# Routing a mixture of experts from unnormalised rows: centred router weights, earlier transposes, norms on another engine

## The diff under test

- Sequence 0 to 5 and text tiles 0 and 1 (eight tiles) are transposed as they are in `H`, in PE's iteration of sequence 6 (`h_transpose`, four groups of four, in bank bO0); the other three tiles later, also from `H`.
- The router's weights are multiplied with the norm's weights at the start (`flc` is a transposed copy of them, a new load of 192 single values), and the mean of each column is subtracted from them in sequence 6 (`centred_router`), with the sums made by PE beside the vocabulary mean. The logits then lack the row's positive scale, which the expert's choice doesn't need; `exponents` puts it in before the exponential.
- The vocabulary mean is summed and projected in bank bO0 and the additions of cN to the A tiles go from GpSimd to VectorE (two instructions of four tiles). `wte_mean` stands one score round later in PE's queue.
- Norms: one group of nine slots. The centred rows of these nine are made by ScalarE together with the base rows, behind `routed(0)`; those of the last two slots stay on VectorE. The norm's weights are no longer in the payload: the block loop multiplies them in when VectorE copies the transposed rows, and the rows that aren't kept get them in four more multiplications.
- GpSimd's scatters wait slot by slot; the powers of the last two groups stand between scatters (after slots 0 and 4). `place` does the block table's comparison after the positions, and one of its operations moves into `keep`. In the last sequence's projection PE waits for each part of the copies by itself, and the warm-up products are 3, 10 and 34 in place of 12 and 28.

The diff, cut to its core:

```diff
-GROUPS = [(0, 8), (8, 9), (9, 10), (10, 11)]
+GROUPS = [(0, 9), (9, 10), (10, 11)]
...
             pool.wait_ge(zero_done, 16 * (XROWS // (ZB * T)))
-            for B, (k0, k1) in enumerate(STAGE):
-                pool.wait_ge(pos_ready, B + 1)
-                pool.wait_ge(base_ready, k1)
-                for j in range(k0, k1):
-                    scatter(j)
+            n0 = STAGE[0][1]
+            pool.wait_ge(pos_ready, 1)
+            pool.wait_ge(rp_ready, 1)
+            for j in range(n0):
+                pool.wait_ge(cen_ready, j + 1)
+                pool.wait_ge(base_ready, j + 1)
+                scatter(j)
+                if j == 0:
+                    ffn_rsqrt(1)
+                elif j == 4:
+                    ffn_rsqrt(2)
+            pool.wait_ge(pos_ready, 2)
+            pool.wait_ge(rp_ready, 2)
+            for j in range(n0, SLOTS):
+                pool.wait_ge(norm_ready, j - n0 + 1)
+                pool.wait_ge(base_ready, j + 1)
+                scatter(j)
...
-            def bases(g):
+            def bases(g, k0=None, k1=None):
                 act.wait_ge(basepar_ready, g + 1)
-                for k in range(*GROUPS[g]):
+                lo, hi = GROUPS[g]
+                for k in range(lo if k0 is None else k0, hi if k1 is None else k1):
+                    if g == 0:
+                        nc.scalar.activation(norm[:, k, :], H[:, ORD[k], :], ACT.Identity, bias=nmc[:, k:k + 1],
+                                             scale=rsq[:, 1, k:k + 1]).then_inc(cen_ready, 1)
                     nc.scalar.activation(base[:, k, :], H[:, ORD[k], :], ACT.Identity, bias=nmb[:, k:k + 1],
                                          scale=rsq1[:, k:k + 1]).then_inc(base_ready, 1)
...
             t_copy(LAST, 4)
             nt_slot(5, 8, bS[0])
+            bases(0, 0, 2)
             lx_exp(0)
+            bases(0, 2, 4)
             o_copy(LAST, 3)
-            bases(0)
+            bases(0, 4)
...
+            def centred_router():
+                dve.wait_ge(avg_sum, 1)
+                link(nc.vector.scalar_tensor_tensor(wr_sb[:, :, :], bO[0][0:EC, 2:2 + EXP].unsqueeze(1).to_broadcast([EC, 2, EXP]),
+                                                    -1.0 / EMB, wr_sb[:, :, :], ALU.mult, ALU.add))
...
+                nc.vector.tensor_scalar(cN[:, :], bO[0][:, 0:EMB], cst[:, C_NA:C_NA + 1], -1.0, ALU.mult, ALU.mult)
+                nc.vector.tensor_copy(cS[:, :], bO[0][:, 0:EMB]).then_inc(c_used, 1)
+                dve.wait_ge(c_used, 1)
+                for q in range(2):
+                    rows4 = H[:, 4 * q:4 * q + 4, :]
+                    nc.vector.tensor_tensor(rows4, rows4, cN[:, :].unsqueeze(1).to_broadcast([128, 4, EMB]), ALU.add).then_inc(hc_ready, 1)
...
             residual_b(1)
+            row_max(LAST, 0)
+            centred_router()
             mean()
-            row_max(LAST, 0)
-            mean_rows()
-            dve.wait_ge(ohz_ready, 3)
-            row_stats(KB[0], KB[1] + 1)
             t_low(b, 3)
             row_factor(LAST, 0)
+            mean_rows()
             t_low(b, 4)
-            dve.wait_ge(hc_ready, 1)
-            row_stats(0, 3)
+            dve.wait_ge(ohz_ready, 3)
+            mean_text()
             row_max(LAST, 1)
-            row_stats(3, 6)
+            row_stats(0, 4)
             e_copy(b, 3)
             row_factor(LAST, 1)
-            variance(0)
             value_low(LAST)
+            row_stats(4, 8)
             row_max(LAST, 2)
             row_factor(LAST, 2)
-            row_scales(0)
-            centre(0, 4)
             residual(b)
-            dve.wait_ge(j_used, LAST)
-            row_stats(8, 9)
-            variance(1)
             t_low(LAST, 0)
             t_low(LAST, 1)
             row_max(LAST, 3)
             row_max(LAST, 4)
-            centre(4, 8)
+            dve.wait_ge(j_used, LAST)
+            row_stats(8, 9)
             row_factor(LAST, 3)
             row_factor(LAST, 4)
-            weighted(0)
             e_copy(LAST, 0)
             t_low(LAST, 2)
+            variance(0)
             e_copy(LAST, 1)
-            norms(1)
             e_copy(LAST, 2)
+            t_low(LAST, 3)
+            t_low(LAST, 4)
+            row_scales(0)
+            base_factors(0)
...
             routed(0)
+            exponents(0)
+            keep(0)
+            probability(0)
+            place(0)
+            e_copy(LAST, 3)
             residual(LAST)
             dve.wait_ge(j_used, NBATCH)
             row_stats(9, 10)
-            variance(2)
-            keep(0)
-            e_copy(LAST, 3)
-            norms(2)
-            place(0)
+            variance(1)
+            norms(1)
             residual_b(2)
             row_stats(10, 11)
-            variance(3)
-            norms(3)
+            variance(2)
             routed(1)
+            norms(2)
+            exponents(1)
             keep(1)
+            probability(1)
             place(1)
...
             dve.wait_ge(base_ready, SLOTS)
+            for j0, j1 in ((0, 6), (6, 8), (8, 10), (10, 11)):
+                n, b0 = j1 - j0, ORD[j0]
+                last = nc.vector.tensor_tensor(drow[:, b0:b0 + n, :], norm[:, j0:j1, :],
+                                               flnb[:, :].unsqueeze(1).to_broadcast([128, n, EMB]), ALU.mult)
+            link(last)
...
-                nc.vector.tensor_copy(xT, bT[1][0:EC, 0:2 * T].rearrange("p (k n) -> p k n", k=2)).then_inc(xT_ready, 1)
+                nc.vector.tensor_tensor(xT, bT[1][0:EC, 0:2 * T].rearrange("p (k n) -> p k n", k=2),
+                                        flc[:, :].unsqueeze(2).to_broadcast([EC, 2, T]), ALU.mult).then_inc(xT_ready, 1)
...
+            def h_transpose(n):
+                pe.wait_ge(hc_ready, 1 if n < 2 else 3)
+                if n:
+                    pe.wait_ge(nT_ready, n)
+                else:
+                    pe.wait_ge(c_used, 1)
+                j0, k = n // 2 * 4, n % 2
+                for j in range(4):
+                    last = nc.tensor.transpose(bO[0][0:EC, j * 128:(j + 1) * 128], H[:, ORD[j0 + j], k * EC:(k + 1) * EC], ident)
+                last.then_inc(nT_sum, 1)
...
                 if final:
                     project_b(0)
                     project_b(1)
-                    wte_mean()
                 pe.wait_ge(t_used, t_before(b, "z") + 1)
                 score(b + 1, 0)
                 p_transpose(b, 3)
                 if final:
+                    wte_mean()
+                project(b, 0, 4)
+                if final:
                     mean_projected()
-                    pe.wait_ge(c_used, 1)
-                    pe.wait_ge(jb_used, 2)
-                project(b, 0, 4)
                 p_transpose(b, 4)
                 score(b + 1, 1)
+                if final:
+                    h_transpose(0)
+                    pe.wait_ge(jb_used, 2)
                 value(b, 3)
+                if final:
+                    h_transpose(1)
                 project(b, 4, 10)
+                if final:
+                    h_transpose(2)
                 score(b + 1, 2)
+                if final:
+                    h_transpose(3)
                 project(b, 10, WCH)
...
             start(LAST)
+            pe.wait_ge(nT_ready, 4)
             value(LAST, 0)
             p_transpose(LAST, 2)
+            pe.wait_ge(exp_ready, SPR * LAST + 4)
+            logits(0, 4, 2)
             value(LAST, 1)
+            logits(4, 8, 4)
             value(LAST, 2)
             pe.wait_ge(exp_ready, SPR * NBATCH)
-            pe.wait_ge(norm_ready, 1)
-            n_transpose(0, 4, 0, bS[0])
-            pe.wait_ge(o_used, 4 * LAST + 3)
-            n_transpose(0, 4, 1, bO[0])
+            pe.wait_ge(j_used, LAST)
+            slot_transpose(8, bS[0])
             p_transpose(LAST, 3)
+            p_transpose(LAST, 4)
             project(LAST, 0, 4)
...
-            project(LAST, 8, 12)
-            logits(4, 8, 4)
             logits(8, 9, 5)
-            project(LAST, 12, WCH)
-            value(LAST, 3)
+            project(LAST, 4, 12)
...
+            value(LAST, 3)
             pe.wait_ge(t_used, TPB * NBATCH)
             pe.wait_ge(tl_used, 5 * NBATCH)
             expert_rank(0)
+            project(LAST, 12, WCH)
+            project_b(2, 0, 9)
+            pe.wait_ge(j_used, NBATCH)
+            slot_transpose(9, bS[0])
             project_b(2, 9, WCH)
-            pe.wait_ge(norm_ready, 3)
-            slot_transpose(9, bS[0])
             logits(9, 10, 6)
-            pe.wait_ge(norm_ready, 4)
+            pe.wait_ge(jb_used, 3)
             slot_transpose(10, bO[1])
             logits(10, 11, 7)
+            stay_warm(bJ, 3)
...
-            stay_warm(bJ, 12)
+            stay_warm(bJ, 10)
...
-            stay_warm(bJ, 28)
+            stay_warm(bJ, 34)
```

More of the change, by code:

```diff
@@ L463, in _ @@
             normalise(LAST, range(3, SPR))
-            for g in range(1, len(GROUPS)):
-                ffn_rsqrt(g)
```

(41 more changed lines are left out.)

121 lines of the change are left out of this document (50 added, 71 removed).

## The computation

```
x = (h - mean(h)) / sqrt(var(h) + 1e-5)                     # layer norm, no weights
normed = x * rsqrt(mean(x^2) + 1e-6) * ln_w                 # RMS norm
logits = normed @ w_router                                  # 16 experts
expert = argmax(logits); router_prob = max(softmax(logits))
priority = running count of the rows of an expert in a sequence, kept if <= 64
y = relu(normed @ wi[expert]) @ wo[expert]                  # 192 -> 768 -> 192
out = h + x + router_prob * (y if kept else normed)
```

## Where the time went without the edit

| | us |
|---|---|
| median of three runs | 404.13 |
| lowest and highest | 402.66, 408.88 |
| the profiled execution, its own time | 407.17 |
| its span, first to last instruction | 405.4 |

### Profiler output for the unedited kernel

One profiled execution on the slowest core, in us unless ns is written; L12 is line 12 of the kernel. 1 busy time (PEld: TensorE's weight loads), 2 busy tenths in 40 slices (PEclk: granted clock), 3 DMA queues, 4 the chain that ended last, 5 costly groups with the idle time before them and its releaser, 6 DMA issues.

```text
span 405.4 us, 6821 instructions
## 1 busy us (share of the span) xinstructions
PE 351.3 (87%) x2349; PEld 318.5 (79%) x2349; DVE 227.6 (56%) x566; ACT 122.4 (30%) x424; POOL 172.8 (43%) x183
## 2 busy tenths in 40 slices
PE   6987699999898998989988697898469599999992
PEld 2866599897897988979978696897225599999992
DVE  3278368686685786867888869534660112222221
ACT  1065254537434463445420244313100011111110
POOL 3065653954837639467360453100647401111121
PEclk9699889999999999999999998898768869999998
DMA  7599999797997998989799970000231349999930
GB/s 216 188 389 303 212 207 263 156 196 221 190 219 214 193 262 159 206 229 200 160 281 249 242 176 0 2 1 2 94 128 30 84 148 285 274 277 284 277 100 16
DMA packets 19968, 74.29 MB, mean 183 GB/s; under 512 B 3180, under 2 KB 8813, under 8 KB 18666
## 3 DMA queue, kind: packets, MB, share of 16 engines
q0 software_dynamic: 7344, 30.57, 37.3%
q1 hardware_dynamic: 9898, 40.40, 33.2%
q10 hardware_dynamic: 2704, 3.04, 2.5%
HBM read 66.12 MB, written 9.25 MB: 186 GB/s over the span
## 4 chain that ended last, share of the span: by engine, by line
PE 32%; issue 22%; DVE 17%; POOL 15%; DMA 6%; ACT 3%; another core or an unknown queue 3%; POOLq 1%; DVEq 0%; SPq 0%; ACTq 0%
PE bO L1136 13%; PE bE L1136 9%; POOL AwA L389 5%; PE bS L1136 5%; DMA wbuf<-in_wte 4%; POOL PA L415 3%; POOL wbuf L400 3%; DVE wx L806 2%; POOL AwB L389 2%; DMA AwA<-in_patches 2%; ACT PA L538 2%; PE bJ L1136 1%; DVE H L896 1%; DVE negmax L749 1%
## 5 line engine op out<-in xcount | busy, mean ns | idle before, releaser
L538 ACT ACTIVATE PA<-bS,negmax 128x128 f32<-128x128 f32 x96 | 34.0, 366 | 95.0 <-DVE negmax L749 95.0
L389 POOL TENSOR_TENSOR AwA<-zT,w 96x512 f32<-96x512 f32 x45 | 53.4, 1517 | 3.3 <-ACT zT L520 3.3
L1136 PE MATMUL bJ<-wo_sb,oTA 128*128 128x192 f32 x288 | 52.3, 332 | 0.9 <-DVE cN L894 0.9
L1136 PEld LDWEIGHTS bS<-zT,AwA 96*128 96x128 f32 x384 | 48.4, 198 | 1.2
L1136 PE MATMUL bO<-PA,wx 96*128 96x112 f32 x384 | 48.1, 285 | 1.0 <-DVE PA L1110 0.5
L1136 PEld LDWEIGHTS bO<-PA,wx 96*128 96x128 f32 x384 | 47.6, 201 | 1.5 <-DVE PA L1110 0.8
L1136 PE MATMUL bS<-zT,AwA 96*128 96x128 f32 x384 | 48.4, 281 | 0.0
L1136 PEld LDWEIGHTS bJ<-wo_sb,oTA 128*128 128x128 f32 x288 | 47.3, 194 | 1.2 <-DVE cN L894 1.2
L415 POOL TENSOR_TENSOR PA<-PA,rn 128x512 f32<-128x512 f32 x24 | 25.5, 1064 | 47.3 <-DVE rn L761 47.2
L474 POOL DMA_INDIRECT out<-PA,yrow x16 | 15.0, 940 | 66.9 <-DVE PA L1125 62.7
L1136 PE MATMUL bE<-wx,AwA 128*112 128x192 f32 x192 | 36.1, 339 | 4.2 <-issue 2.5
(11 more groups left out here) (244 smaller groups left out, 706.3 us busy)
## 6 DMA issues: line engine op xcount, KB each, us to landing
wbuf<-in_wte POOLq DMA_DIRECT2D x20, 1344.0 KB, 12.8
wx<-in_wi SPq DMA_DIRECT2D x16, 576.0 KB, 7.1
wx<-in_wo SPq DMA_DIRECT2D x16, 576.0 KB
wx<-in_wte SPq DMA_DIRECT2D x6, 1344.0 KB, 8.4
dispatched<-zeros SPq DMA_DIRECT2D x7, 675.5 KB, 10.3
wbuf<-in_wte SPq DMA_DIRECT2D x2, 1344.0 KB, 11.4
AwA<-dispatched ACTq DMA_DIRECT2D x14, 168.9 KB
wo_sb<-in_wo_attn SPq DMA_DIRECT2D x1, 1728.0 KB, 6.7
```

The source lines that it names most:

```text
L389: nc.gpsimd.tensor_tensor(o, zT[:, k, ss].unsqueeze(1).to_broadcast(list(o.shape)), w2[:, k, hs].unsqueeze(2).to_broadcast(list(o.shape)), ...
L538: last = nc.scalar.activation(PA[:, h, :], bank[:, j * SA:(j + 1) * SA], ACT.Exp, bias=negmax[:, h:h + 1], accum_out=lsum[:, h:h + 1])
L1136: return nc.tensor.matmul(o, l, r, start=start, stop=stop, skip_group_check=True)
```

## On the chip

The kernel now needs 5.2% less time.

| | before | after |
|---|---|---|
| median of the runs compared, us | 406.5 (402.7 to 413.4, 10 runs) | 383.97 (382.8 to 384.6, 10 runs) |
| ratio | 1 | 0.948, 95% interval 0.945 to 0.951 |
| profiled execution, us | 407.17 | 385.64 |
| its span, us | 405.4 | 383.8 |

What follows compares the result with a forecast made beforehand. A chain of waits bounds the kernel, from when the logits exist through routing, block table and PE's warm-up. The terms bring the first block 10.5 us earlier; off the median of 404.13 that gives 393.6 us, range 385 to 402.

Steps and rivals of the forecast that it cites:

- The mean: Vocabulary mean's addition moved from POOL to DVE: batch 6's B values start at 229.2 us, 2.8 earlier.
- Routing of stage 0: From stage 0's logits at 257.0 to its positions at 266.9 instead of 284.33; norms on ScalarE cost nothing.
- Batch 6's tail: From batch 6's B values to the last batch's first value product: that product at 244.1 us, 4.1 earlier.
- Last batch to the logits: From the last batch's first value product to stage 0's logits: 12.9 us (11.1 to 14.2) instead of 21.1.
- The last text group: Last text group's projection to stage 1's logits: projection takes 8 us, logits at 277.3, 12.4 earlier.
- Routing of stage 1: From stage 1's logits to its positions: 7.9 us instead of 6.6, positions at 285.2, 11.2 earlier.
- Table and warm-up: Block table at 286.4 to 288.8, then 34 warm-up products, 11.0 us: first block's transpose at 299.5, 10.5 earlier.
- Blocks: First two expert blocks take what they took; if late by POOL's direct stores, they end 9.9 us earlier.
- The signs of being wrong that I named: Last batch's values waiting for DVE, second positions after 289, scatters waiting for ScalarE, first two blocks over 20 us.
- Rival (a): More comes back: PE at full clock in warm-up and second block, 387.1 us, 381 if first block shrinks; chance 0.17.
- (b): PE's answers come late while POOL sends descriptors: three more late by 2.45, 401.0 us, no change; chance 0.20.
- (c): Slower: waits drop PE's clock on some 27 us of path work, up to 420.6 us; chance 0.07.

Runs made afterwards that it cites:

- the pair of holds: Kernel after with TensorE held some 3.4 us ahead of the last batch's values: 395.0 us when idle, 388.1 us when filled with sixteen products.
- The three parts that were undone: Kernel after with, one per run: the mean's add back on GpSimd, 389.9 us; nine centrings on VectorE, 386.7; transposes back in the last batch, 391.7.
- the first run: Kernel after with the eight tiles' mean added by GpSimd in one instruction instead of by VectorE in two: 389.9 us.
- the third: Kernel after with sixteen transposes and their copies back in the last batch, and the projection products back ahead of the logits: 391.7 us.

## Looking back

### Why the prediction was right in direction and short in size

- **The mean, Routing of stage 0.** Right within 0.5 us in length (positions 9.5 behind the logits, 9.9 forecast); the norms on ScalarE cost nothing. The two adds took 2.18 where 1.75 was taken from one instruction of as many columns; that GpSimd's normalise, allowed for in the 229.2, did not get in between made up for it.
- **Batch 6's tail, Last batch to the logits.** Mechanism right, terms too small: 13.7 instead of 14.9, and 11.1 (242.48 to 253.62) where 12.9 was taken from bounds of 11.1 to 14.2. The low bound had the clock restored in full, and that is what happened (1.00 from 240 to 259); the pair of holds shows what a gap there would cost.
- **The last text group, Routing of stage 1.** 8.2 instead of 9.9: both halves of the projection at full clock, 6.3 where 8 was taken from 6.8 to 10.1. Stage 1 took 7.4 of 7.9.
- **Table and warm-up.** 11.2 from the second positions to the first transpose, 14.3 forecast. The table's answer was prompt, the lower bound, 1.2 below the middle; the warm-up products took 0.27 (9.19 by 34), priced at 0.323 from a row of mixed clock.
- **Blocks.** "The first two take what they took" failed: 17.2 instead of 19.9, as less of the second block ran at half clock: its first product took 2.93 instead of 5.46, its second (4.15) is still at half clock. That their lateness hangs on the direct stores held, and was worth more than the text made of it: 8.5 us lie there still.

The step that failed is how the clock was priced. In three terms (batch 6's tail, the last batch, the last text group) I took a middle between half-clock and full-clock rows, as if each gap were judged alone, and for the warm-up and the second block I kept the clock of the kernel before. With the gaps closed the three went to their low ends or below together, and the other two part of the way. The prompt table answer is not the clock's. The signs of being wrong that I named did not come: all four watched for a slower result. Rival (a) has the mechanism, and its price for warm-up and second block alone, 387.1, was still too small, as it left out the terms ahead. Rivals (b) and (c) did not come: no answer was late ahead of the blocks, and no half clock shows from 230 to 271.

The three parts that were undone cost 5.9, 2.7 and 7.3, together some 16 of the 22.5 between the medians, though the first run adds a wait and the third undoes two parts. The scatters slot by slot, the later block comparison and the new numbers of warm-up products were not undone by themselves.

### What to carry to other kernels

Where TensorE's timeline has gaps of 2 to 4 us with half clock behind them in a chain of small stages, price a change that closes them with the clock restored in all these stages together, not stage by stage. Read the clock behind each gap first, as not every gap costs it (2.71 did not here). Independent products belong behind the product that another engine is about to read, so that they fill its time. When the first steps of a phase are late by an unknown queue, look at what GpSimd issues beside them: plain stores on another queue gave 8.5 us here.

### What the runs showed of the hardware

- An idle gap of 3.02 us on PE cost 4.27 us beyond itself: the ten microseconds behind it ran at 1.2 GHz though PE was busy for 9.3 of them. Half clock also followed a gap of 1.98, and did not follow one of 2.71. The kernel before, with more gaps, took from 395.0 us (mean clock 0.955) to 413.4 over its runs, with a mean clock of 0.934 at 408.8; the one after, from 382.8 to 386.1 (0.954 to 0.966).
- A scatter issued while VectorE multiplies two tensors took 2.20 to 3.38 us instead of 0.98 and ended 0.8 to 0.9 behind the multiplies (283.66 behind 282.85; 284.04 behind 283.18), in either form of the multiply. The Trainium skill, SBUF — State Buffer, section SBUF: two separate sides, describes descriptors of the GpSimd queue that wait while VectorE runs an operation in a 2-port mode and so holds a port that both share. The rows look like such a wait, but no run shows that these multiplies, which read two tensors, hold a port.
- Beside GpSimd's add of 3.42 us, VectorE's three text-row instructions took 4.72 instead of 1.06.
- In the kernel after, VectorE took up a result of PE 2.0 us behind the end of GpSimd's eleven indirect stores, 5.8 behind the end of PE's product; in the run with the scatters held for the second positions it was 3.2 behind the stores (311.81 behind 308.63). Among five scatters it waited 0.35 for the table. What tells the two apart is open.
